# A two-layer gated cross-attention kernel: first loads, first-layer chain, filler products on PE, and the feed-forward rounds changed together

## What was changed

- The first context chunk is loaded ahead of x; Wkv, its bias, Wq and its bias are loaded from ScalarE's queue, the last two after the first chunk has landed.
- In layer 0, tanh(g) * bp is added to x before the products, so the residual is one operation. The rows are rounded without the division by the standard deviation, which goes into the scale of the product. Rounding is by adding 1.5 * 2^23 in f32, taken off again in ScalarE's copy. The feed-forward matrix is held as rounded values times scale in f32, and its product and the bias are one operation.
- `keep_clock(n)` puts n products of 128x512 bf16, with results that nothing reads, into PE's stream at five places, seven times in all.
- ScalarE copies the turned weights of layer 1 after the first turned rows, two at a time.
- In the feed-forward rounds the sum in the rounding is bf16 (with another constant), PE projects two slices ahead, and the output is finished and stored in two halves.

```diff
@@ first loads (SyncE)
+                load_chunk(sp, 0)
                 sp.dma_start(x_sb[:, :, :], x_rows).then_inc(x_loaded, 16)
-                load_chunk(sp, 0)
-                sp.dma_start(bkv_bc[:, :], bkv.partition_broadcast(KT)).then_inc(wkv_loaded, 16)
-                sp.dma_start(wkv[:, :, :], Wkv.rearrange("(c p) n -> p c n", p=128)).then_inc(wkv_loaded, 16)
                 load_chunk(sp, 1)
-                sp.dma_start(wq, Wq.rearrange("(c p) n -> p c n", p=128)).then_inc(wq_loaded, 16)
-                sp.dma_start(bq_bc, bq.partition_broadcast(RT)).then_inc(wq_loaded, 16)
@@ ScalarE
+                act.dma_start(wkv[:, :, :], Wkv.rearrange("(c p) n -> p c n", p=128)).then_inc(wkv_loaded, 16)
+                act.dma_start(bkv_bc[:, :], bkv.partition_broadcast(KT)).then_inc(wkv_loaded, 16)
+                act.wait_ge(ctx_loaded[0], 16)
+                act.dma_start(wq, Wq.rearrange("(c p) n -> p c n", p=128)).then_inc(wq_loaded, 16)
+                act.dma_start(bq_bc, bq.partition_broadcast(RT)).then_inc(wq_loaded, 16)
                 copy_context(0, 0, 0)
@@ rounding to fp8 (VectorE)
-            def to_fp8(step, out_ap, src, power, total):
+            def to_fp8(step, out_ap, src, power, total, lift=1.5 * 2.0 ** 20):
-                step(nc.vector.tensor_scalar(power, power, 2.0 ** -6, 1.5 * 2.0 ** 20, ALU.max, ALU.mult))
+                step(nc.vector.tensor_scalar(power, power, 2.0 ** -6, lift, ALU.max, ALU.mult))
...
-            total = q1T
+            total = q1T[:, 0, 0:ROWS].bitcast(BF16).rearrange("p (a r) -> p a r", r=ROWS)
@@ VectorE, layer 0
-                def quantise(z, src, r):
+                def centre_and_quantise(src, r):
 
                     J = half(r)
-                    step(nc.vector.tensor_reduce(z[:, 0, J], src, AX_X, ALU.max, apply_absolute_value=True))
-                    step(nc.vector.tensor_scalar(z[:, 6, J], z[:, 0, J], 1.0 / 127.0, 1e-30, ALU.mult, ALU.max))
-                    step(nc.vector.reciprocal(z[:, 7, J], z[:, 6, J]))
-                    step(nc.vector.tensor_tensor(r16[:, J, :], src, per_row(z[:, 7, J], D), ALU.mult))
+                    m, z = mom4[:, 1, J, :], st[:, 1, :, J]
+                    rows = range(2 * r, 2 * r + 2)
+                    for j in rows:
+                        nc.vector.bn_stats(mom4[:, 1, j, 0:6], src[:, j, :]).then_inc(steps4, 1)
+                    wait_two()
+                    for j in rows:
+                        nc.vector.bn_aggr(mom4[:, 1, j, 6:8], mom4[:, 1, j, 0:6]).then_inc(steps4, 1)
+                    wait_two()
+                    nc.vector.tensor_scalar(m[:, :, 8], m[:, :, 7], EPS, None, ALU.add).then_inc(var_ready, 1)
+                    for j in rows:
+                        nc.vector.tensor_scalar(xs[:, j, :], src[:, j, :], mom4[:, 1, j, 6:7], None, ALU.subtract).then_inc(steps4, 1)
+                    wait_two()
+                    step(nc.vector.tensor_reduce(z[:, 0, :], xs[:, J, :], AX_X, ALU.max, apply_absolute_value=True))
+                    step(nc.vector.tensor_scalar(z[:, 5, :], z[:, 0, :], 1.0 / 127.0, 1e-30, ALU.mult, ALU.max))
+                    step(nc.vector.reciprocal(z[:, 7, :], z[:, 5, :]))
+                    for j in rows:
+                        nc.vector.tensor_scalar(xc[:, j, :], xs[:, j, :], st[:, 1, 7, j:j + 1], ROUND, ALU.mult, ALU.add) \
+                            .then_inc(steps4 if j == rows[0] else row_ready, 1)
+                    step.n += 1
+                    dve.wait_ge(std_ready, r + 1)
+                    step(nc.vector.reciprocal(m[:, :, 10], m[:, :, 9]))
+                    step(nc.vector.tensor_tensor(z[:, 6, :], z[:, 5, :], m[:, :, 10], ALU.mult))
...
-                nc.vector.tensor_copy(kb[:, :, :], kst[:, 1, :].unsqueeze(2).to_broadcast([128, 2, 128])).then_inc(kb_ready, 1)
                 step(nc.vector.tensor_tensor(k_r16[:, :, :], kTf[:, :, :], per_row(kst[:, 2, :], D), ALU.mult))
-                nc.vector.tensor_copy(k_rb[:, :, :], k_r16[:, :, :]).then_inc(k_rb_ready, 1)
-                dve.wait_ge(sf_ready, 1)
-                step(nc.vector.tensor_copy(sf_bc[:, :], banks[1][0:RT, 0:D]))
+                nc.vector.tensor_tensor(kTf[:, :, :], k_r16[:, :, :], per_row(kst[:, 1, :], D), ALU.mult).then_inc(k_fqT_ready, 1)
+                dve.wait_ge(fb_loaded, 48)
+                dve.wait_ge(gates_ready, 1)
+                step(nc.vector.scalar_tensor_tensor(out=x_sb[:, :, :], in0=over_rows(bp_bc), scalar=tg[:, 0:1], in1=x_sb[:, :, :],
+                                                    op0=ALU.mult, op1=ALU.add))
                 dve.wait_ge(k_back_ready, 1)
-                step(nc.vector.tensor_copy(k_int[:, :, :], banks[2][:, 0:256].bitcast(BF16).rearrange("p (c n) -> p c n", n=D)))
+                nc.vector.tensor_copy(k_fq[:, :, :], banks[2][:, :].rearrange("p (c n) -> p c n", n=D)).then_inc(k_back_ready, 1)
...
                 for r in range(2):
-                    J = half(r)
                     for j, p in products(1, r):
-                        nc.vector.tensor_tensor(y[:, j, :], p, bp_bc, ALU.add).then_inc(steps4, 1)
+                        nc.vector.scalar_tensor_tensor(out=x1[:, j, :], in0=p, scalar=tg[:, 0:1], in1=x_sb[:, j, :],
+                                                       op0=ALU.mult, op1=ALU.add).then_inc(steps4, 1)
                     wait_two()
-                    step(nc.vector.scalar_tensor_tensor(out=x1[:, J, :], in0=y[:, J, :], scalar=tg[:, 0:1], in1=x_sb[:, J, :],
-                                                        op0=ALU.mult, op1=ALU.add))
-
-                    step(norm(1, x1, r))
-                    quantise(st[:, 1, :, :], xs[:, J, :], r)
-                    nc.vector.tensor_copy(rb[:, J, :], r16[:, J, :]).then_inc(row_ready, 1)
+                    centre_and_quantise(x1, r)
                 for r in range(2):
                     J = half(r)
                     for j, p in products(2, r):
-                        nc.vector.scalar_tensor_tensor(out=y[:, j, :], in0=p, scalar=st[:, 1, 6, j:j + 1], in1=sf_bc[:, :],
-                                                       op0=ALU.mult, op1=ALU.mult).then_inc(steps4, 1)
+                        nc.vector.scalar_tensor_tensor(out=y[:, j, :], in0=p, scalar=st[:, 1, 6, j:j + 1], in1=fbq[:, :],
+                                                       op0=ALU.mult, op1=ALU.add).then_inc(steps4, 1)
                     wait_two()
-                    step(nc.vector.tensor_tensor(y[:, J, :], y[:, J, :], over_rows(fbq[:, :], 2), ALU.add))
@@ VectorE, rounds and output
                     to_fp8(step, h8_i, hact[:, :, :].rearrange(flat), power[:, :, :].rearrange(flat),
-                           total[:, :, :].rearrange(flat)).then_inc(act_rdy, 1)
+                           total.rearrange(flat), 1.5 * 2.0 ** 4).then_inc(act_rdy, 1)
                     dve.wait_ge(act_rdy, i + 1)
-                dve.wait_ge(prod_ready, 7)
-                for j in range(NRT):
-                    nc.vector.tensor_copy(yb[:, j, :], banks[4 + j][0:RT, 0:D]).then_inc(steps4, 1)
...
+                for r in range(2):
+                    J = half(r)
+                    dve.wait_ge(prod_ready, 7 + r)
+                    for j in range(2 * r, 2 * r + 2):
+                        nc.vector.tensor_copy(yb[:, j, :], banks[4 + j][0:RT, 0:D]).then_inc(steps4, 1)
+                    wait_two()
+                    nc.vector.scalar_tensor_tensor(out=y[:, J, :], in0=yb[:, J, :], scalar=tg[:, 3:4], in1=x3[:, J, :],
+                                                   op0=ALU.mult, op1=ALU.add).then_inc(out_ready, 1)
@@ ScalarE
-                act.wait_ge(wT_ready, 1)
-                for k in range(4):
-                    nc.scalar.activation(wT[:, k, :, :], banks[4 + k][:, :].rearrange("p (c e) -> p c e", e=D), ACT.Copy) \
-                        .then_inc(wT_copied, 1)
-
                 for r in range(2):
                     rows_out(1, aT, r)
+                    act.wait_ge(wT_ready, 1)
+                    for k in (2 * r, 2 * r + 1):
+                        nc.scalar.activation(wT[:, k, :, :], banks[4 + k][:, :].rearrange("p (c e) -> p c e", e=D), ACT.Copy) \
+                            .then_inc(wT_copied, 1)
+
                 for r in range(2):
                     root(1, r)
-                    rows_out(2, rbT, r)
+                    rows_out(2, q1T, r, -ROUND)
@@ PE
+                def keep_clock(products, bank=7):
+
+                    for _ in range(products):
+                        pe.matmul(banks[bank][:, :], identb[:, :], w8[:, 0:512], start=True, stop=True)
+
                 def turn_and_multiply(n, src, srcT, w):
                     for r in range(2):
+                        if n == 2 and r == 1:
+                            keep_clock(4)
                         turn_rows(n, src, r)
...
                     if k == 2:
-                        pe.wait_ge(k_rb_ready, 1)
+                        keep_clock(7, 3)
```

(72 more changed lines are left out.)

## What the kernel has to compute

```
x = x + tanh(g_xattn[0]) * L0_xattn(layernorm(x), ctx)      # q, k, v, weights rounded to 8 bits; out @ Wp + bp
x = x + tanh(g_ffn[0])   * L0_ffn(layernorm(x))
    # L0_ffn: bq = fake_quant(bias); xq = fake_quant(x, -1); kq = fake_quant(kernel, 0)
    #         y = relu(xq @ kq + bq); return fake_quant(y, -1)
    # fake_quant: s = max|x| / 127; clip(round(x / s), -127, 127) * s
x = x + tanh(g_xattn[1]) * L1_xattn(layernorm(x), ctx)      # softmax(q k^T / 16) v, then wo
x = x + tanh(g_ffn[1])   * L1_ffn(layernorm(x))
    # L1_ffn: qdot(a, w) = dot(a.astype(e4m3), w.astype(e4m3)) -> bf16
    #         qdot(gelu(qdot(x, w_gating[0])) * qdot(x, w_gating[1]), w_linear)
```

## Baseline

| | us |
|---|---|
| median of 3 runs | 1297.97 (1296.71 to 1298.0) |
| profiled execution, its own time | 1296.83 |
| its span | 1295.1 |
| PE busy / VectorE / ScalarE / GpSimd | 1149.4 / 1125.9 / 943.0 / 895.3 |
| VectorE busy in 1140 to 1160 (20 us) | 17.94 |
| PE busy in 1140 to 1160 | 6.31 |
| granted clock in 1150 to 1170, share of full | 0.50 |
| granted clock in 1250 to 1260 | 0.50 |
| spacing of the last weight loads of PE L1410, (1175.35 - 1173.09) / 6 | 0.377 |
| PE L1507's third projection, 8 products, at 1276.10 | 1.67 |

### One profiled run, no edit

How to read it: one execution, slowest core, us unless ns; L and a number is a source line. 1 busy time by engine, 2 the same in 40 slices (tenths; PEclk the granted TensorE clock), 3 DMA queues, 4 the chain that set the end, 5 groups by cost and what they waited for, 6 DMA issues and landing times. The chain is left out here.

```text
span 1295.1 us, 30728 instructions
## 1 busy us (share of the span) xinstructions
PE 1149.4 (89%) x9967; PEld 693.0 (54%) x9967; DVE 1125.9 (87%) x1976; ACT 943.0 (73%) x1527; POOL 895.3 (69%) x803
## 2 busy tenths in 40 slices
PE   5999999619999999999999999999999999639954
PEld 4888888502555555555555555555555555424532
DVE  3778888889999999999999999999999999283346
ACT  2344444344999999999999999999999999521212
POOL 1255554572899999999999888999888888610100
PEclk9999999856999999999999999999999999868976
DMA  4355555456776776766777876776776665595900
GB/s 150 122 195 194 201 190 202 114 149 170 137 134 114 135 147 115 146 139 125 138 143 124 136 143 127 132 141 132 129 144 132 120 106 112 104 300 158 279 7 14
DMA packets 418864, 184.63 MB, mean 143 GB/s; under 512 B 376275, under 2 KB 405995, under 8 KB 418776
## 3 DMA queue, kind: packets, MB, share of 16 engines
q1 hardware_dynamic: 395736, 152.82, 55.2%
q10 hardware_dynamic: 19584, 18.44, 4.4%
q0 software_dynamic: 3456, 12.29, 3.8%
HBM read 63.04 MB, written 32.35 MB: 74 GB/s over the span
## 5 line engine op out<-in xcount | busy, mean ns | idle before, releaser
L923 ACT ACTIVATE probs<-x_ps,nbias,sq_tile 128x1000 uint8<-128x1000 f32 x672 | 785.8, 1198 | 24.6 <-PE x_ps L855 14.2
L943 DVE TENSOR_REDUCE mx<-m_ps 128x500 f32 (+1 forms) x1344 | 798.6, 667 | 4.3 <-PE m_ps L847 3.8
L827 POOL CAST probsT<-words 125x1024 bf16<-125x1024 uint8 x672 | 674.0, 1041 | 91.2 <-PE o_ps L867 52.5
L847 PE MATMUL m_ps<-keys,q_stat 128*128 128x500 bf16 x1344 | 489.2, 381 | 30.5 <-PEq L672 23.3
L855 PE MATMUL x_ps<-keys,q_stat 128*128 128x500 bf16 x1344 | 399.5, 379 | 16.7 <-ACT probs L923 10.2
L867 PEld LDWEIGHTS o_ps<-v_int,probsT 125*128 125x128 bf16 x5376 | 294.1, 96 | 198.8 <-issue 5.1
L867 PE MATMUL o_ps<-v_int,probsT 125*128 125x32 bf16 x5376 | 321.2, 177 | 4.6 <-POOL probsT L827 4.6
L847 PEld LDWEIGHTS m_ps<-keys,q_stat 128*128 (+1 forms) x1344 | 130.2, 97 | 178.2 <-DVE mx L943 89.0
L395 PE MATMUL kv_ps<-wkv,v_int 128*125 128x256 f32 x768 | 182.2, 381 | 0.0
L395 PEld LDWEIGHTS kv_ps<-wkv,v_int 128*125 128x125 f32 x768 | 135.9, 189 | 23.3 <-issue 0.2
L923 ACT ACTIVATION_READ_ACCUMULATOR probs<-x_ps,nbias,sq_tile (+1 forms) x672 | 144.2, 215 | 0.0
(11 more groups left out here) (223 smaller groups left out, 780.6 us busy)
## 6 DMA issues: line engine op xcount, KB each, us to landing
kT_split<-v_int ACTq DMA_DIRECT2D x72, 250.0 KB, 3.3
keys<-kT_split SPq DMA_DIRECT2D x240, 75.0 KB, 2.6
v_int<-in_ctx SPq DMA_DIRECT2D x24, 500.0 KB
ctxT<-v_int SPq DMA_DIRECT2D x24, 500.0 KB, 4.4
v_int<-ctxT SPq DMA_DIRECT2D x4, 1500.0 KB, 8.0
keys<-ctxT SPq DMA_DIRECT2D x4, 1500.0 KB, 15.7
v_int<-in_ctx POOLq DMA_DIRECT2D x12, 500.0 KB, 12.9
words<-probs SPq DMA_TRANSPOSE x336, 3.3
```

The lines of the kernel that those rows point to most:

```text
L827: m = nc.gpsimd.tensor_copy(probsT[0:KT, u % RING, r, :, :], pairs[:, :, :, r])
L847: pe.matmul(m_ps[:, k % MB, 0:CH], q_flat[:, bass.ds(n * 128, 128)], keys[pair % 2][:, k * CH:(k + 1) * CH], start=True, stop=True).then_i ...
L923: nc.scalar.activation(probs[:, at:at + len(ks) * CH // BLK, 0:BLK].rearrange("p (a b) c -> p a b c", a=len(ks)), x_ps[:, k % XB:k % XB + ...
L943: nc.vector.tensor_reduce(mx[:, bass.ds(in_pair(n, pair), 1), k], m_ps[:, k % MB, 0:CH], AX_X, ALU.max).then_inc(max_ready, 1)
```

## On the chip

The kernel now needs 1.4% less time.

The changed kernel takes 1279.64 us (median of 4 runs, 1276.8 to 1281.84) against 1297.82 us (4 runs). The ratio is 0.986, 95% interval 0.984 to 0.9881: 18.2 us less. The profiled execution took 1279.67 us, its span is 1277.9 us.

The account below looks back on a forecast made before the run. The long middle stays untouched; VectorE's nearly gapless chain bounds the first layer. Loads 1 us, first layer with the query and key projection 7, feed-forward rounds and end 9: together 17 us, so 1281 us, range 1276 to 1288.

Parts of the forecast that it names:

- First loads on two queues: Kernel start, where PE waits 5.32 us for the second context chunk: same bytes on two queues, 1 us, between -1 and 3.
- Shorter chain of VectorE in layer 0: First layer: bp add, cast, bias add and square-root wait leave VectorE's path, some 1.8 us a half, 3.5 us in all.
- the f32 products hide behind VectorE: First layer: turning and multiplying in f32 costs PE up to 1 us, hidden behind VectorE.
- Copies of the weights behind the first turned rows: First layer: the copies of wT placed behind aT give 0.5 us.
- The projection of queries and keys: After the first layer: 8.94 us begun at the low clock; 16 products at 0.377 us take 6.0, so 2.9 back.
- The f32 sum in bf16: Feed-forward rounds: two f32 steps of 1.09 us become bf16 ones of about 0.63, four times, 3.7 us.
- the wait for the third slice: Feed-forward rounds: the 2.95 us wait goes, as the third slice's projection no longer stands behind the second's activation.
- First projection of the rounds at the full clock: Start of the feed-forward rounds: falls from 3.17 us to the third's 1.67 us, 1.5 us.
- Last products and the output in halves: End of the kernel: the last products and the output in halves give 1 us.
- The strongest case against: Low-clock fillers delay ready work: 12 us layer one, 8 before rounds, queues cost 1; 1302 us. Slower overall: 0.03.

## Looking back

### Why the prediction was right

The main cause of the 18.2 us is work and waiting taken off the path of VectorE in two short stretches at the end of the kernel. With all filler products taken out the changed kernel took 1284.03 us: 13.8 us stand without them, and they give 4.4 us. In the feed-forward rounds, putting the f32 sum back alone gave 1281.89 us and lengthened the rounds by 3.2 us; projecting one slice ahead alone gave 1282.41 us and lengthened them by 3.0 us. In layer 0's tail, putting the old rounding chain and the old preparation of the feed-forward matrix back alone gave 1287.59 us, from 1279.64. By the stretches of the profile 4.6 us of this are the chain and 1.0 the preparation; 2.6 come from seven fillers that then stand in front of a late turn, and belong to neither kernel. The single effects overlap and need not add up.

The predicted 1281 us lies 1.4 us above the measured time. The two largest terms, VectorE's chain and the rounds, were right in kind and nearly in size. That the sum came so close is in part luck: the loads and the clock gave some 3 us less than was booked, and the stretch ahead of the chain, the chain and the last products some 3.6 us more. Step by step:

- **First loads on two queues, 1 us.** Nothing of it was measured. The first key reduction began 0.45 us earlier, at 24.56 us against 25.01, but in six further kernels with the same new loads at 24.85 to 25.57 us. The second context chunk, for which PE waits, was turned at 17.57 us in both kernels, though its load no longer stood behind wkv and its bias in one queue; the first came 0.76 us earlier and gave nothing. The old order of the loads was not put back by itself.
- **Shorter chain of VectorE in layer 0, 3.5 us.** Right in kind, somewhat small: from VectorE's first step on the products to PE's last turn it took 26.41 us and takes 22.11, 4.3 us; 26.69 with the old chain put back, and 22.42 without fillers. The two steps for bp and the residual, 0.76 and 0.75 us, became one of 0.88, so they gave 0.63 us a half and not the 0.75 reckoned; the stretch as a whole gave 2.15 us a half where 1.8 was forecast. That the f32 products hide behind VectorE held too: each half's eight take 1.98 us, and VectorE goes from the first chain to the second with no wait.
- **Copies of the weights behind the first turned rows, 0.5 us.** Too small for its stretch: from the last copy of the attention's output to VectorE's first step on the products it took 13.66 us and takes 10.94, 2.7 us less. 1.0 us of this lies ahead of VectorE's scaling of that output (7.80 us, now 6.82) and is a step that was missed: the preparation of the feed-forward matrix. Before, PE waited for the scale of the matrix and turned it, and VectorE waited for two turned results; now the scale is not turned. The other 1.7 us lie behind the scaling. ScalarE copied the turned rows 3.11 us after it, behind the weights, and now does so after 1.44 us. With the old order of the copies put back alone, 0.7 us of it came back; the rest was not run by itself.
- **The projection of queries and keys, 2.9 us from the clock.** In the profiled execution it gave 0.96 us, 8.94 to 7.98: the granted clock fell from 2.4 to 1.2 GHz inside it, from 1162 to 1165 us, after PE had been busy 10.67 of the 12 us up to 1160. In four other kernels with the fillers it took 6.28 us, which is 2.66 us back; in a fifth, with the old rounding chain, 7.98 us again. So the step had its size in some executions and a third of it in others. The Trainium skill, "TensorE: Matmul & The Clock Gate", section "What's actually happening", says that the clock has two states, 1.2 and 2.4 GHz, and follows how busy PE has lately been. The windows at 1.00 and 0.51 of the full clock agree with the two states; but with the same work up to that point the clock fell in one execution and held in three, so where it falls was not to be read from the stream of work alone.
- **The f32 sum in bf16, 3.7 us, and the wait for the third slice, 2.95 us.** From the first slice's product to the last slice's products it took 22.36 us and takes 16.24, 6.1 us against 6.65. The two steps of a slice went from 1.09 to 0.63 us each and the slices from 4.86 to 3.92 us apart. The wait shrank to 0.56 us and did not vanish: in the profiled execution the third projection ran at the low clock, 3.15 us. In a kernel in which only the order of ScalarE's copies differed, the clock held, the wait was gone, and the stretch took 15.71 us, the full 6.65 less. One reading of the forecast was off: before, the third slice's projection stood behind the first slice's rounding and its products (they began at 1269.13 us, it at 1270.88), not behind the second's activation. Two slices ahead mends that as well. The Trainium skill, "VectorE: DVE Perf Modes", section "What auto-detection actually checks", says that an operation with two tensor inputs takes its faster mode if every tensor is of 16 bits and read in steps of one element. This trace agrees: with an f32 output 128x896 took 1.09 us, with only bf16 0.63.
- **First projection of the rounds at the full clock, 1.5 us.** Measured 1.48 us, 3.17 to 1.69; without fillers it is 3.17 us again. This is the fillers' surest gain. The 1.67 us that it was measured by are those of the kernel's fourth projection; its third took 3.19 us.
- **Last products and the output in halves, 1 us.** From the start of the last slice's products to the end of the span 8.49 us became 6.93, 1.56 us, though those products still run at the low clock, 1.95 us. It was not run by itself.

The strongest case against, fillers that stand cold in front of ready work for some 20 us, did not come true (its 1302 us adds 12, 8 and 1 us to 1281 and leaves the 1 us booked for the loads in; without it the sum is 1303): in the long groups each took about 0.22 us, at the full clock, and PE was still idle 0.8 to 1.3 us ahead of three of the four turns behind them. In small it was seen at the first seven fillers, which stand ahead of the turn of the feed-forward matrix: they took 1.67 to 3.19 us, as the clock had come back or not, and VectorE waited up to 0.67 us behind them in three kernels with the new preparation of the matrix, and 4.39 us with the old one.

### What to carry to other kernels

Read such a change stretch by stretch from one fixed station to the next: a term of the sum that looks right can hide a stretch that moved five times as much as was booked for it (2.7 us for 0.5), and a term that looks met can be scatter (0.45 us at the first loads), which shows when the same station is read in every kernel that shares the code. Put fillers into PE's waits only behind the last wait that could be late, and count them at the low clock where PE has been at it; book the clock's gain as a range, since the profile of one execution need not show it. When one part is undone alone, look for what the rest of the change does in its place: of 8.0 us that the old chain seemed to cost, 2.6 were fillers in front of a late turn.

### What the runs showed of the hardware that was not expected

- With identical work on PE up to 1160 us the granted clock held through the query and key projection in three kernels' executions (6.28 us) and fell to 1.2 GHz inside it in the changed kernel's (7.98 us). With 25 instead of 20 fillers ahead of layer 0's last turn it held too, so that settles nothing.
- In the rounds, too, the clock came and went: the second projection took 1.67 us with the f32 sum put back, 2.08 in the changed kernel and 2.90 with the five fillers more, all behind the same 24 fillers. The rounds, from the first slice's product to the last slice's products, took 15.71 to 17.63 us in five kernels with the same code there but for the fillers. The changed kernel's four runs spread over 5.0 us (1276.8 to 1281.84) and those of the kernel before, taken beside them, over 1.3 us; but beside later experiments the kernel before spread over 3.1 and 6.1 us (seven runs each). Whether the clock makes the spread was not tested.
